# GIN pass: order of ScalarE's and VectorE's operations inside a pipeline step, and fixed addresses for VectorE's selections and statistics

## The chip, the cores and the metric

The kernel runs on one NeuronCore of a Trainium2 chip. The metric is the device time of one execution in microseconds (us); lower is better. TensorE does the matrix products, ScalarE and VectorE the elementwise work, GpSimd the indirect gathers and one subtraction, SyncE issues most DMAs.

## The reference

Two graph layers over 50000 nodes and 50000 edges, sorted by destination, feature width 256, all in float32. The change touches only the first layer:

```
e   = edge_attr @ W_edge + b_edge            # 50000 x 128 @ 128 x 256
msg = relu(x[src] + e)
agg = segment_sum(msg, dst)                  # 50000 x 256
h   = (1 + eps) * x + agg
h   = relu(h @ W1 + b1) @ W2 + b2            # two dense layers 256 x 256
h   = batchnorm(h over all nodes), relu
x1  = layernorm(x + h)
```

Then three graph convolutions with symmetric degree normalisation, a residual and a second layer norm. They are other passes of the kernel, with code that the change leaves alone.

## The kernel before

The program is a sequence of passes, each a block with one instruction stream per engine: constants and a search for the edge range of each node tile, the GIN pass (`gin_pass`, the formula above up to the second dense layer, plus batch-norm statistics), the norm pass, two convolution passes and a last pass.

The GIN pass works on pairs of 128-node tiles: 196 pairs of 256 nodes (`NP`). Two pairs make a quad, whose edges lie in 5 blocks of 128 edges: the even pair brings 3 new blocks, the odd pair 2. For each pair q there are these operations, each on its own engine. "hi" and "lo" are the two parts into which a float32 operand is split so that TensorE can multiply with reduced-precision passes.

- ScalarE: `attr_hi` (rounded edge attributes), `edge_ps` bias (the edge bias written into PSUM, line 1015), `msg_hi` (rectified and rounded messages, L1023), `h0t_hi` (L1004), `h1t_hi` and `h1t` (two activations each, L986), `h2t` (two activations, L996).
- VectorE: `raw` (edge term plus gathered rows, L1080), `gin_select` (one-hot selection matrices, 3 instructions for an even and 4 for an odd pair, L551), `msg_lo` (L1114), `h0` (L1071; the profile names it h), `h0t_lo` (L1100), `h1t_lo` (L1093), `bn_stats` (two instructions, L1106). Once for 4 quads, at the head of a group of 8 steps, it also builds the table of gather indices and places (`table`).
- GpSimd: five gathers of `rows` for a quad (L488) and `attr_lo` for each pair (L920).
- TensorE: `agg_ps` (messages summed by selection matrices, L565), `edge_ps` (L951), `h1t_ps` and `h2t_ps` (dense layers, L585).

The order is written by hand as a software pipeline. `pipeline` (L115) runs steps; in step k an engine executes, one after the other, the operations written in `step(at)`, and `at(lag)` gives the pair q = k - lag, or nothing outside 0 to 195. So an operation in `at(5)` works on pair k - 5 in step k. Each engine executes its stream in the order written; between engines there are only semaphores, which count finished operations. `pair.done()` is "this pair's operation has finished", `pair.before(2)` is "that of the pair two earlier has", which is how double buffers are freed. The steps of the first three groups (24 steps) and of the last groups are unrolled with constant addresses; the 160 in between run in a hardware loop, where addresses depend on a register.

The lags are the same on all engines: in one step k VectorE and ScalarE both meet `at(8)` and `at(10)`, and VectorE's `raw`, `at(4)`, is of the pair k - 4, which is the pair that ScalarE's bias, `at(2)` with `rows_added` and `pair.before(2)`, waits for.

TensorE's order in a step is agg `at(6)`, edge `at(3)`, h1 `at(9)`, h2 `at(11)`; it is not changed. Line 986's first activation waits for `h1_done` of its own pair and for `h2_done` of the pair two earlier, which is TensorE's last product of the step before.

Of the kernel before, what the change touches and what calls it, by code (L numbers as in the profile page):

```python
# [20 lines left out]
P = 128  # L21
D = 256
# [24 lines left out]
GROUP = 8  # L47
# [10 lines left out]
ALU = mybir.AluOpType  # L58
ACT = mybir.ActivationFunctionType
# [9 lines left out]
SPLIT = ("w_edge", "w1", "w2", "g1", "g2", "g3")  # L69

# [91 lines left out]
def constants(nc, keep, dram):  # L162

    c = keep
    with ExitStack() as stack:
        m = Memory(nc, stack)
        weights_in = m.sem("weights_in")
        pool_done = c["pool_done"]
        dve_done = m.sem("const_dve_done")
# [14 lines left out]
        with nc.Block() as block:  # L184

            @block.sync
            def _(sp):
                def load(out, in_):
                    sp.dma_start(out, in_).then_inc(weights_in, 16)

                load(c["w_edge"][:], dram["w_edge"][:, :])
                for name in ("w1", "w2", "g1", "g2", "g3"):
                    load(wide[name][:], dram[name].rearrange("(c p) m -> p c m", p=P))
                for name in ("b1", "b2", "gamma", "beta"):
                    for h in range(2):
                        load(c[name][:, h:h + 1], dram[name][h * P:(h + 1) * P].rearrange("(p o) -> p o", o=1))
                sp.wait_ge(weights_in, 16 * (6 + 8))
# [33 lines left out]
            def _(dve):  # L231
# [15 lines left out]
                dve.wait_ge(weights_in, 16 * (6 + 8))  # L247
# [30 lines left out]
def search(nc, keep, dram):  # L278
# [7 lines left out]
    with ExitStack() as stack:  # L286
# [23 lines left out]
        chain = m.sem("search_chain")  # L310
        looked = m.sem("search_looked")

        with nc.Block() as block:
# [21 lines left out]
            def _(dve):  # L335
# [12 lines left out]
                dve.wait_ge(chain, 3)  # L348
                nc.vector.tensor_scalar(upto[:], limit[:], rows[:, COLS:COLS + 1], None, ALU.is_le).then_inc(chain, 1)
                dve.wait_ge(chain, 4)  # L350
# [3 lines left out]
                dve.wait_ge(chain, 6)  # L354
                nc.vector.tensor_reduce(broken[:, 7:8], falls[:], AX.X, ALU.add).then_inc(chain, 1)
                dve.wait_ge(looked, LIMITS)
# [3 lines left out]
                dve.wait_ge(chain, 8)  # L360
                nc.vector.tensor_reduce(count[0:NQ], less[0:NQ], AX.X, ALU.add).then_inc(chain, 1)
                dve.wait_ge(chain, 9)
                nc.vector.tensor_tensor(partly[0:NQ], count[0:NQ], found[0:NQ, :, COLS + 2], ALU.mult)\
                    .then_inc(chain, 1)
                dve.wait_ge(chain, 10)
                nc.vector.tensor_tensor(before[0:NQ], partly[0:NQ], found[0:NQ, :, COLS + 1], ALU.add)\
                    .then_inc(chain, 1)
                dve.wait_ge(chain, 11)
                nc.vector.tensor_scalar(rel[0:NQ], before[0:NQ, 1:LIMITS], before[0:NQ, 0:1], None, ALU.subtract)\
                    .then_inc(chain, 1)  # L370
                dve.wait_ge(chain, 12)
# [4 lines left out]
                dve.wait_ge(chain, 13)  # L376
                nc.vector.tensor_reduce(nbroken[:], broken[:], AX.X, ALU.add).then_inc(chain, 1)
                dve.wait_ge(looked, LIMITS + 1)
                nc.vector.tensor_scalar(c["starts"][0:1, 0:NQ], start_row, 0.0, float(E), ALU.max, ALU.min)
                dve.wait_ge(looked, LIMITS + 2)  # L380
                nc.vector.tensor_scalar(c["fast"][:], broken_sum, 0.0, None, ALU.is_equal).then_inc(chain, 1)
                dve.wait_ge(chain, 15)
# [5 lines left out]
            @block.tensor  # L388
            def _(pe):
                pe.wait_ge(chain, 5)  # L390
# [4 lines left out]
                pe.wait_ge(chain, 11)  # L395
                nc.tensor.matmul(start_row, before[0:NQ, 0:1], c["ident"][0:NQ, 0:NQ],
                                 start=True, stop=True).then_inc(looked, 1)
                pe.wait_ge(chain, 14)
                nc.tensor.matmul(broken_sum, c["ones"][:], nbroken[:], start=True, stop=True).then_inc(looked, 1)
# [145 lines left out]
def select_matrices(nc, c, pair, select):  # L545


    for b in range(FIRST + pair.odd):
        tiles = [j for j in range(2) if b in tile_blocks(pair, j)]
        first, end = tiles[0] * P, (tiles[-1] + 1) * P  # L550
        last = nc.vector.tensor_scalar(select[:, b, first:end],  # L551
                                       c["iota32"][:, pair.odd * PAIR + first:pair.odd * PAIR + end],
                                       c["place"][:, bass.ds(pair.quad, 1), pair.odd + b], None, ALU.is_equal)
    return last
# [275 lines left out]
def gin_pass(nc, keep, dram):  # L830
# [3 lines left out]
    with ExitStack() as stack:  # L834
# [24 lines left out]
        after = m.sb("place_after", [P, GROUP_QUADS, BLOCKS])  # L859
        windows_in = m.sem("windows_in")  # L860
# [22 lines left out]
        with nc.Block() as block:  # L883
# [89 lines left out]
            def _(act):  # L973
# [3 lines left out]
                def step(at):  # L977
                    if pair := at(10):
# [20 lines left out]
                    if pair := at(8):  # L999
                        b = pair.slot % 2  # L1000
                        act.wait_ge(h0_done, pair.done())
                        if pair.has(2):
                            act.wait_ge(h1_done, pair.before(2))
                        nc.scalar.copy(h0t_hi[:, b], h0[:, b]).then_inc(h0_rounded, 1)  # L1004
                    if pair := at(2):
                        b = pair.slot % 2
                        act.wait_ge(loaded[pair.place], pair.group_landed(2))
                        if pair.has(2):
                            act.wait_ge(edge_done, pair.before(2))
                        nc.scalar.copy(attr_hi[:, b, 0:pair.new * P], attr[:, pair.place, 0:pair.new * P]).then_inc(attr_rounded, 1)  # L1010
                    if pair := at(2):
                        b = pair.slot % 2
                        if pair.has(2):
                            act.wait_ge(rows_added, pair.before(2))
                        nc.scalar.copy(edge_ps[:, b, 0:pair.new], c["b_edge"][:].rearrange("p (o d) -> p o d", o=1)
                                       .broadcast_to([P, pair.new, D])).then_inc(biased, 1)
                    if pair := at(5):
                        b = pair.slot % 2
                        act.wait_ge(rows_added, pair.done())
                        half, blocks = pair.quad_slot % 2, slice(*pair.blocks)  # L1020
                        if pair.has(pair.block_life):
                            act.wait_ge(agg_done, pair.before(pair.block_life))
                        nc.scalar.activation(msg_hi[:, half, blocks], raw[:, b, 0:pair.new], ACT.Relu).then_inc(msg_rounded, 1)  # L1023
# [4 lines left out]
            def _(dve):  # L1028
# [35 lines left out]
                def step(at):  # L1064
                    if pair := at(7):
# [17 lines left out]
                    if pair := at(5):  # L1083
                        b, s = pair.slot % 2, pair.slot
                        if pair.has(2):
                            dve.wait_ge(agg_done, pair.before(2))
                        select_matrices(nc, c, pair, select[:, b]).then_inc(select_done, 1)
# [7 lines left out]
                    if pair := at(8):  # L1095
                        b = pair.slot % 2
                        dve.wait_ge(h0_rounded, pair.done())
                        if pair.has(2):
                            dve.wait_ge(h1_done, pair.before(2))
                        nc.vector.tensor_tensor(h0t_lo[:, b], h0[:, b], h0t_hi[:, b].bitcast(F32),  # L1100
                                                ALU.subtract).then_inc(h0_split, 1)
# [7 lines left out]
                    if pair := at(5):  # L1109
                        b = pair.slot % 2  # L1110
                        half, blocks = pair.quad_slot % 2, slice(*pair.blocks)

                        dve.wait_ge(msg_rounded, pair.done())
                        nc.vector.scalar_tensor_tensor(out=msg_lo[:, half, blocks], in0=raw[:, b, 0:pair.new],  # L1114
                                                       scalar=0.0, in1=msg_hi[:, half, blocks].bitcast(F32), op0=ALU.max, op1=ALU.subtract)\
                            .then_inc(msg_split, 1)
# [575 lines left out]
def gnn(nc, dram):  # L1692
    with ExitStack() as stack:
# [5 lines left out]
        for name in ("x1", "ga", "gb", "base"):  # L1699
# [20 lines left out]
            "rows_in": m.sem("rows_in"), "pool_done": m.sem("pool_done"), "spare": m.sb("spare", [P, 3]),  # L1720
# [54 lines left out]
```

## Time and profile before

| | |
|---|---|
| time, median of 3 runs | 3885.6 us (3884.53 to 3885.89) |
| the profiled execution: its own time / its span | 3893.69 us / 3891.9 us |
| busy, share of the span | TensorE 84%, ScalarE 77%, VectorE 76%, GpSimd 67% |
| constants and search, until the first `raw` | about 0 to 77 us |
| GIN pass | about 77 to 1303 us |
| norm pass | about 1303 to 1820 us |
| convolutions 1 and 2, last pass | about 1820 to 3892 us |

The profiled execution is 8.1 us longer than the median. Busy shares over the whole span say little here, since the passes have different limits; the GIN pass has to be read for itself. In a timeline a row's idle time in square brackets is that of the engine just before the instruction, with the engine that released it; "issue" there means that the profile shows no releaser. Durations include the time in which a result is written, so instructions that follow one another without a gap start less than one duration apart.

### The profile page before, as it was taken

Reading aid. Unit: us, or ns where it says so; the run is one execution under the profiler, and the core shown is the slowest. Engines: PE = TensorE matmul, PEld = TensorE weight load, DVE = VectorE, ACT = ScalarE, POOL = GpSimd, SP = SyncE. Lnnn points to the kernel's source line nnn. Section 1 sums busy time; section 2 is a strip of 40 time slices with the busy share of each in tenths; the row PEclk is TensorE's granted clock in tenths of the full one; section 3 lists DMA queues with packets and bytes.
Section 4 is the critical chain, followed back from the end, with each engine's and each line's share of the span. In section 5 each row is a group of like instructions: output and inputs, shape, how many; then the busy total and the mean of one; then the engine's idle time right before and its main releaser. Section 6 shows DMA issues by size and latency. Waiting matters only on the chain. (4 is left out here: it accounts for less than half of the span.)

```text
span 3891.9 us, 91900 instructions
## 1 busy us (share of the span) xinstructions
PE 3258.0 (84%) x25918; PEld 3171.7 (81%) x25918; DVE 2957.0 (76%) x8173; ACT 2978.3 (77%) x6203; POOL 2607.5 (67%) x2663
## 2 busy tenths in 40 slices
PE   3998888889889544444999999799999979999997
PEld 2888888888888434343999999799999979999997
DVE  4888988998998677775666666466666658888887
ACT  1777777777777487785888888587888759999999
POOL 4666666666665366664777777577777757777773
PEclk7999999999999755556999999999999989999999
DMA  3555555555554399996777777577777769999996
GB/s 94 155 152 152 151 155 156 156 153 150 157 151 135 120 344 340 331 336 221 238 240 235 240 234 239 172 236 236 239 238 235 239 196 293 300 302 299 298 297 213
DMA packets 729629, 858.88 MB, mean 221 GB/s; under 512 B 136335, under 2 KB 616234, under 8 KB 729520
## 3 DMA queue, kind: packets, MB, share of 16 engines
q1 hardware_dynamic: 632218, 652.14, 52.0%
q0 software_dynamic: 94080, 205.08, 19.2%
q10 hardware_dynamic: 3222, 0.43, 0.1%
q8 instruction: 42, 0.69, 0.1%
q14 instruction: 67, 0.55, 0.0%
HBM read 639.00 MB, written 257.52 MB: 230 GB/s over the span
## 5 line engine op out<-in xcount | busy, mean ns | idle before, releaser
L488 POOL DMA_INDIRECT rows<-x_in,node_i x490 | 551.4, 1125 | 165.0 <-issue 126.9
L488 POOL DMA_INDIRECT rows<-gb_scratch,node_i x490 | 501.9, 1024 | 199.7 <-issue 133.2
L488 POOL DMA_INDIRECT rows<-x_scratch,node_i x490 | 500.0, 1020 | 188.9 <-issue 132.3
L488 POOL DMA_INDIRECT rows<-ga_scratch,node_i x490 | 500.2, 1021 | 177.4 <-issue 132.6
L504 DVE TENSOR_SCALAR gcn_select<-iota,place 128x256 fp32r<-128x256 f32 (+2 forms) x980 | 364.6, 372 | 211.6 <-ACT gcn_rows_hi L1487 207.8
L520 PE MATMUL gcn_agg_ps<-gcn_select,gcn_rows_hi 128*128 128x256 f32 (+2 forms) x1960 | 502.4, 291 | 17.2 <-DVE gcn_rows_lo L1458 17.2
L534 PE MATMUL gcn_h_ps<-g_hi,gcn_agg_hi 128*128 128x256 f32 x1568 | 459.2, 293 | 64.4 <-ACT gcn_h_ps L1473 62.2
L520 PE MATMUL gcn_agg_ps<-gcn_select,gcn_rows_lo 128*128 128x256 f32 (+2 forms) x1960 | 484.1, 288 | 0.0
L1449 DVE TENSOR_TENSOR gcn_agg_lo<-gcn_agg_ps,gcn_agg_hi 128x1024 fp32r<-128x1024 f32 x196 | 240.0, 1225 | 281.2 <-ACT gcn_agg_hi L1481 281.2
L534 PE MATMUL gcn_h_ps<-g_lo,gcn_agg_hi 128*128 128x256 f32 x1568 | 448.4, 286 | 0.0
L534 PE MATMUL gcn_h_ps<-g_hi,gcn_agg_lo 128*128 128x256 f32 x1568 | 447.9, 286 | 0.0
L920 POOL TENSOR_TENSOR attr_lo<-attr,attr_hi 128x384 fp32r<-128x384 f32 x196 | 263.3, 1344 | 263.4 <-ACT attr_hi L1010 261.3
L565 PE MATMUL agg_ps<-gin_select,msg_hi 128*128 128x256 f32 (+1 forms) x1372 | 331.7, 281 | 124.6 <-DVE msg_lo L1114 124.6
L986 ACT ACTIVATE h1t_hi<-h1t_ps,b_sb 128x256 fp32r<-128x256 f32 x392 | 164.4, 470 | 352.9 <-issue 275.5
L1201 POOL TENSOR_SCALAR hot_node<-iota,node_in_tile 128x128 bf16<-128x128 f16 x490 | 286.2, 604 | 216.1 <-PE deg_ps L1256 152.3
L1458 DVE TENSOR_TENSOR gcn_rows_lo<-rows,gcn_rows_hi 128x256 fp32r<-128x256 f32 x980 | 405.7, 414 | 0.0
L520 PEld LDWEIGHTS gcn_agg_ps<-gcn_select,gcn_rows_hi 128*128 128x128 f32 x1960 | 374.6, 191 | 17.7 <-DVE gcn_rows_lo L1458 17.7
L1487 ACT CAST gcn_rows_hi<-rows 128x1280 fp32r<-128x1280 f32 x196 | 247.4, 1262 | 184.8 <-DMA rows<-x_scratch,node_i 100.6
L565 PEld LDWEIGHTS agg_ps<-gin_select,msg_hi 128*128 128x128 f32 x1372 | 263.4, 192 | 144.5 <-DVE msg_lo L1114 111.3
L520 PEld LDWEIGHTS gcn_agg_ps<-gcn_select,gcn_rows_lo 128*128 128x128 f32 x1960 | 375.9, 192 | 0.0
L534 PEld LDWEIGHTS gcn_h_ps<-g_hi,gcn_agg_hi 128*128 128x128 f32 x1568 | 301.5, 192 | 75.2 <-issue 73.7
L1473 ACT ACTIVATE gcn_h_ps<-gb_sb,root_degree 128x256 f32<-128x256 f32 x784 | 327.9, 464 | 25.0 <-ACT gcn_h L1494 4.4
(197 smaller groups left out, 12356.4 us busy)
## 6 DMA issues: line engine op xcount, KB each, us to landing
own<-x_t_in SPq DMA_DIRECT2D x196, 256.0 KB
h_scratch<-h2t SPq DMA_DIRECT2D x196, 256.0 KB, 2.5
h2t_in<-h_scratch SPq DMA_DIRECT2D x98, 512.0 KB, 5.4
x_sb<-x_in SPq DMA_DIRECT2D x98, 512.0 KB, 7.1
x_scratch<-x SPq DMA_DIRECT2D x98, 512.0 KB, 5.6
gcn_own<-x_scratch SPq DMA_DIRECT2D x98, 512.0 KB, 4.4
ga_scratch<-gcn_h SPq DMA_DIRECT2D x98, 512.0 KB, 3.3
gcn_own<-ga_scratch SPq DMA_DIRECT2D x98, 512.0 KB
```

What stands on the lines that cost most here:

```text
L488: pool.indirect_dma_start(out=c["rows"][0:n, slot, b], out_offset=None, in_=source[:, :], in_offset=bass.IndirectOffsetOnAxis(ap=c["node"] ...
L504: last = nc.vector.tensor_scalar(select[:, b, 0:end - first], c["iota32"][:, first:end], c["place"][:, bass.ds(quad.q, 1), b], None, ALU.i ...
L520: last = nc.tensor.matmul(out[:, h, first:end], rows[:, b, k, h * P:(h + 1) * P], select[:, b, k, 0:end - first], start=False, stop=k == B ...
L534: last = nc.tensor.matmul(out[:, j], tile_columns(a[:, h], j), w[:, h], start=False, stop=n == len(terms) - 1, skip_group_check=layer is None)
L565: last = nc.tensor.matmul(out[:, h, first:end], rows[:, pair.odd + b, h * P:(h + 1) * P], select[:, b, first:end], start=h == 0 and b == 0 ...
L920: nc.gpsimd.tensor_tensor(attr_lo[:, q % 2, 0:columns], attr[:, q % GROUP, 0:columns], attr_hi[:, q % 2, 0:columns].bitcast(F32), ALU.subt ...
L986: last = nc.scalar.activation(out[:, b, h], h1t_ps[:, h], ACT.Relu, bias=c["b1"][:, h:h + 1])
L1201: last = nc.gpsimd.tensor_scalar(hot_node[:, quad % 2, b], c["iota16"][:, 0:P], node_in_tile[:, quad, b:b + 1], None, ALU.is_equal)
L1449: nc.vector.tensor_tensor(agg_lo[:, b], agg_ps[:, b], agg_hi[:, b].bitcast(F32), ALU.subtract)\
L1458: last = nc.vector.tensor_tensor(rows_lo[:, b, k], c["rows"][:, s, k], rows_hi[:, b, k].bitcast(F32), ALU.subtract)
L1473: last = nc.scalar.activation(h_ps[:, quad.b, j], bias[:], ACT.Identity, scale=c["root"][:, quad.tile(j)])
L1487: nc.scalar.copy(rows_hi[:, b], c["rows"][:, s]).then_inc(rows_rounded, 1)
```

## The change

ScalarE's order inside a step was h1t, h2t, h0t_hi, attr_hi, bias, msg_hi (lags 10, 12, 8, 2, 2, 5). It becomes msg_hi, attr_hi, bias, h0t_hi, h1t, h2t (5, 2, 2, 8, 10, 12).

VectorE's order was h0, raw, select, h1t_lo, h0t_lo, bn_stats, msg_lo (7, 4, 5, 10, 8, 13, 5). It becomes select, msg_lo, h0, raw, h0t_lo, h1t_lo, bn_stats (5, 5, 7, 4, 8, 10, 13).

Selections read their places from a small tile `near`, filled once for a group of 8 pairs by one copy from the table; statistics go to `stats_near` and are copied to `bn_stats` once for a group. So the selections and statistics have constant addresses inside the hardware loop. Each copy has a wait on VectorE's own earlier instructions. The waits of the reordered operations are unchanged. To have semaphores for the copies, two semaphores of the constants and the search are shared (their wait values get an offset); that code does the same work as before.

```diff
# ScalarE, in step(at); the same blocks stood in the order 10, 12, 8, 2, 2, 5
+if pair := at(5):
+    act.wait_ge(rows_added, pair.done())
...
+    nc.scalar.activation(msg_hi[:, half, blocks], raw[:, b, 0:pair.new], ACT.Relu).then_inc(msg_rounded, 1)
+if pair := at(2):
...
+    nc.scalar.copy(attr_hi[:, b, 0:pair.new * P], ...).then_inc(attr_rounded, 1)
+if pair := at(2):
+    if pair.has(2):
+        act.wait_ge(rows_added, pair.before(2))
+    nc.scalar.copy(edge_ps[:, b, 0:pair.new], ...).then_inc(biased, 1)
+if pair := at(8):
+    act.wait_ge(h0_done, pair.done())
...
+    nc.scalar.copy(h0t_hi[:, b], h0[:, b]).then_inc(h0_rounded, 1)
 if pair := at(10):      # h1t_hi, h1t
 if pair := at(12):      # h2t
```

```diff
# VectorE, in step(at)
+if pair := at(5):
+    if pair.has(2):
+        dve.wait_ge(agg_done, pair.before(2))
+    if pair.place == 0:
+        if pair.has(1):
+            dve.wait_ge(select_done, pair.before(1))
+        dve.wait_ge(table_steps, (pair.group + 1) * TABLE_STEPS)
+        nc.vector.tensor_copy(near[:], c["place"][:, bass.ds(pair.group * GROUP_QUADS, GROUP_QUADS), :])\
+            .then_inc(near_ready, 1)
+        dve.wait_ge(near_ready, pair.group + 1)
+    select_matrices(nc, c, pair, select[:, b], near).then_inc(select_done, 1)
+if pair := at(5):       # msg_lo, waits for msg_rounded of its pair; stood last
 if pair := at(7):       # h0
 if pair := at(4):       # raw
+if pair := at(8):       # h0t_lo, waits for h0_rounded of its pair; stood behind h1t_lo
 if pair := at(10):      # h1t_lo, waits for h1_ready of its pair
 if pair := at(13):
     dve.wait_ge(h2_ready, pair.done())
+    if pair.place == 0 and pair.has(GROUP):
+        dve.wait_ge(stats_moved, pair.group)
     for h in range(2):
-        last = nc.vector.bn_stats(c["bn_stats"][:, h, bass.ds(pair.q, 1), :],
+        last = nc.vector.bn_stats(stats[:, h, pair.place:pair.place + 1, :],
                                   h2t[:, pair.slot, h, 0:nodes])
+    if pair.place == GROUP - 1 or pair.last():
+        dve.wait_ge(stats_done, pair.done())
+        nc.vector.tensor_copy(c["bn_stats"][:, :, bass.ds(pair.group * GROUP, pairs), :],
+                              stats[:, :, 0:pairs, :]).then_inc(stats_moved, 1)
```

## Rows read from the trace of the kernel before

**Rows 1.** Busy time by stretch, middle of the GIN pass: start:end, then engines, clock, DMA.

```profile
500.00:900.00 400.00, 356.78 (x2921) 350.39 (x2921) 358.12 (x733) 284.20 (x642) 272.93 (x226) 0.99 0.52 154
```

**Rows 2.** Waits, 100 to 1280 us: who waited for whom, us, times, longest.

```profile
ACT h1t_hi L986 <- issue: 262.4, 149, 5.1
...
PE agg_ps L565 <- DVE msg_lo L1114: 121.4, 95, 1.9
```

**Rows 3.** Timeline of all engines in the loop, 700 to 712 us: start, us, what.

```profile
703.90 1.62 DVE L1114 SCALAR_TENSOR_TENSOR msg_lo<-raw,msg_hi 128x512 fp32r<-128x512 f32 x1 [0.33 <-ACT msg_hi L1023]
703.95 1.01 POOL L920 TENSOR_TENSOR attr_lo<-attr,attr_hi 128x384 fp32r<-128x384 f32 x1
703.98 0.28 PE L585 MATMUL h2t_ps<-h1t_hi,w_lo 128*128 128x256 f32 x1
704.34 0.84 ACT L986 ACTIVATE h1t_hi<-h1t_ps,b_sb 128x256 fp32r<-128x256 f32 x2 [0.48 <-issue]
705.07 0.84 ACT L986 ACTIVATE h1t<-h1t_ps,b_sb 128x256 f32<-128x256 f32 x2
...
705.57 0.33 PE L565 MATMUL agg_ps<-gin_select,msg_hi 128*128 128x128 f32 x1 [1.31 <-DVE msg_lo L1114]
```

**Rows 4.** Timeline of VectorE alone in the loop, 500 to 510 us.

```profile
499.97 1.04 DVE L551 TENSOR_SCALAR gin_select<-iota,place 128x128 fp32r<-128x128 f32 x4
...
506.12 0.73 DVE L1071 SCALAR_TENSOR_TENSOR h<-own,self_w,agg_ps 128x512 f32<-128x512 f32 x1
506.78 0.68 DVE L1080 TENSOR_TENSOR raw<-edge_ps,rows 128x512 f32<-128x512 f32 x1
507.38 0.80 DVE L551 TENSOR_SCALAR gin_select<-iota,place 128x256 fp32r<-128x256 f32 x3
508.10 0.68 DVE L1093 TENSOR_TENSOR h1t_lo<-h1t,h1t_hi 128x512 fp32r<-128x512 f32 x1
508.70 0.68 DVE L1100 TENSOR_TENSOR h0t_lo<-h,h0t_hi 128x512 fp32r<-128x512 f32 x1
509.30 0.74 DVE L1106 BATCH_NORM_STATS2 bn_stats<-h2t 128x256 f32 x2
509.96 0.94 DVE L1114 SCALAR_TENSOR_TENSOR msg_lo<-raw,msg_hi 128x768 fp32r<-128x768 f32 x1
```

**Rows 5.** Timeline of VectorE, 90 to 260 us: ramp and unrolled steps.

```profile
95.23 0.95 DVE L1080 TENSOR_TENSOR raw<-edge_ps,rows 128x768 f32<-128x768 f32 x1
...
99.48 1.46 DVE L551 TENSOR_SCALAR gin_select<-iota,place 128x256 fp32r<-128x256 f32 x3
...
207.60 0.69 DVE L1114 SCALAR_TENSOR_TENSOR msg_lo<-raw,msg_hi 128x512 fp32r<-128x512 f32 x1 [0.32 <-ACT msg_hi L1023]
```

**Rows 6.** Timeline of ScalarE in the ramp and in the loop.

```profile
96.22 0.80 ACT L1015 COPY edge_ps<-b_edge_sb 128x768 f32<-128x768 f32 x1 [2.85 <-DVE raw L1080]
96.96 0.62 ACT L1023 ACTIVATE msg_hi<-raw 128x512 fp32r<-128x512 f32 x1
...
507.18 0.65 ACT L1004 CAST h0t_hi<-h 128x512 fp32r<-128x512 f32 x1
507.69 0.44 ACT L1010 CAST attr_hi<-attr 128x256 fp32r<-128x256 f32 x1
507.99 0.63 ACT L1015 COPY edge_ps<-b_edge_sb 128x512 f32<-128x512 f32 x1
```

**Rows 7.** Timeline of GpSimd in the ramp and in the loop.

```profile
98.56 1.70 POOL L920 TENSOR_TENSOR attr_lo<-attr,attr_hi 128x384 fp32r<-128x384 f32 x2
...
508.21 1.77 POOL L920 TENSOR_TENSOR attr_lo<-attr,attr_hi 128x256 fp32r<-128x256 f32 x1 [2.57 <-ACT attr_hi L1010]
```

**Rows 8.** Groups of VectorE's instructions: 130 to 230 (unrolled: first form constant addresses), 500 to 900 us.

```profile
L1106 DVE BATCH_NORM_STATS2 bn_stats<-h2t 128x6 f32<-128x256 f32 x20 | 7.4, 411 | 0.0
...
L1106 DVE BATCH_NORM_STATS2 bn_stats<-h2t 128x256 f32 x128 | 47.6, 412 | 0.0
```

**Rows 9.** Busy time by stretch, half a microsecond behind a gap of TensorE.

```profile
197.50:198.00 0.50, 0.50 (x4) 0.50 (x4) 0.50 (x2) 0.50 (x1) 0.50 (x1) 0.50 0.52 197
```

More of the change, by code:

```diff
@@ L69 @@
 SPLIT = ("w_edge", "w1", "w2", "g1", "g2", "g3")
+WEIGHTS_LANDED = 16 * (6 + 8)
+CONSTANT_STEPS = len(SPLIT) + 10
 class Pair:
@@ L166, in constants @@
         m = Memory(nc, stack)
-        weights_in = m.sem("weights_in")
+        weights_in = c["weights_in"]
         pool_done = c["pool_done"]
-        dve_done = m.sem("const_dve_done")
+        dve_done = c["early_steps"]
         iota_i = m.sb("iota_i", [P, QUAD], I32)
@@ L245, in _ @@
                 nc.vector.tensor_copy(c["iota32"][:], iota_i[:])
-                dve.wait_ge(weights_in, 16 * (6 + 8))
+                dve.wait_ge(weights_in, WEIGHTS_LANDED)
                 for name in SPLIT:
@@ L309, in search @@
         pool_done = c["pool_done"]
-        chain = m.sem("search_chain")
-        looked = m.sem("search_looked")
+        chain, first_step = c["early_steps"], CONSTANT_STEPS
+        looked, first_look = c["weights_in"], WEIGHTS_LANDED
         with nc.Block() as block:
@@ L389, in _ @@
             def _(pe):
-                pe.wait_ge(chain, 5)
+                pe.wait_ge(chain, first_step + 5)
                 for t, eighth in enumerate(EIGHTHS):
@@ L542, in tile_blocks, with select_matrices @@
     return range(max(t - 1, 0) - pair.odd, t + 2 - pair.odd)
-def select_matrices(nc, c, pair, select):
+def select_matrices(nc, c, pair, select, near):
     for b in range(FIRST + pair.odd):
@@ L552, in select_matrices @@
                                        c["iota32"][:, pair.odd * PAIR + first:pair.odd * PAIR + end],
-                                       c["place"][:, bass.ds(pair.quad, 1), pair.odd + b], None, ALU.is_equal)
+                                       near[:, pair.quad_slot, pair.odd + b:pair.odd + b + 1], None, ALU.is_equal)
     return last
@@ L859, in gin_pass @@
         after = m.sb("place_after", [P, GROUP_QUADS, BLOCKS])
+        near = m.sb("place_near", [P, GROUP_QUADS, BLOCKS])
+        stats = m.sb("stats_near", [P, 2, GROUP, 6])
+        near_ready = m.sem("near_ready")
+        stats_moved = m.sem("stats_moved")
         windows_in = m.sem("windows_in")
@@ L977, in step @@
                 def step(at):
+                    if pair := at(5):
+                        b = pair.slot % 2
+                        act.wait_ge(rows_added, pair.done())
+                        half, blocks = pair.quad_slot % 2, slice(*pair.blocks)
+                        if pair.has(pair.block_life):
+                            act.wait_ge(agg_done, pair.before(pair.block_life))
+                        nc.scalar.activation(msg_hi[:, half, blocks], raw[:, b, 0:pair.new], ACT.Relu).then_inc(msg_rounded, 1)
+                    if pair := at(2):
+                        b = pair.slot % 2
+                        act.wait_ge(loaded[pair.place], pair.group_landed(2))
+                        if pair.has(2):
+                            act.wait_ge(edge_done, pair.before(2))
+                        nc.scalar.copy(attr_hi[:, b, 0:pair.new * P], attr[:, pair.place, 0:pair.new * P]).then_inc(attr_rounded, 1)
+                    if pair := at(2):
+                        b = pair.slot % 2
+                        if pair.has(2):
+                            act.wait_ge(rows_added, pair.before(2))
+                        nc.scalar.copy(edge_ps[:, b, 0:pair.new], c["b_edge"][:].rearrange("p (o d) -> p o d", o=1)
+                                       .broadcast_to([P, pair.new, D])).then_inc(biased, 1)
+                    if pair := at(8):
+                        b = pair.slot % 2
+                        act.wait_ge(h0_done, pair.done())
+                        if pair.has(2):
+                            act.wait_ge(h1_done, pair.before(2))
+                        nc.scalar.copy(h0t_hi[:, b], h0[:, b]).then_inc(h0_rounded, 1)
                     if pair := at(10):
@@ L998, in step @@
                         last.then_inc(h2_ready, 1)
[L999 to L1023, printed above, removed]
                 pipeline(act, step)
@@ L1064, in step @@
                 def step(at):
+                    if pair := at(5):
+                        b, s = pair.slot % 2, pair.slot
+                        if pair.has(2):
+                            dve.wait_ge(agg_done, pair.before(2))
[8 more added lines that the diff above has]
+                    if pair := at(5):
+                        b = pair.slot % 2
+                        half, blocks = pair.quad_slot % 2, slice(*pair.blocks)
+                        dve.wait_ge(msg_rounded, pair.done())
+                        nc.vector.scalar_tensor_tensor(out=msg_lo[:, half, blocks], in0=raw[:, b, 0:pair.new],
+                                                       scalar=0.0, in1=msg_hi[:, half, blocks].bitcast(F32), op0=ALU.max, op1=ALU.subtract)\
+                            .then_inc(msg_split, 1)
                     if pair := at(7):
@@ L1082, in step @@
                             .then_inc(rows_added, 1)
-                    if pair := at(5):
-                        b, s = pair.slot % 2, pair.slot
+                    if pair := at(8):
+                        b = pair.slot % 2
+                        dve.wait_ge(h0_rounded, pair.done())
                         if pair.has(2):
-                            dve.wait_ge(agg_done, pair.before(2))
-                        select_matrices(nc, c, pair, select[:, b]).then_inc(select_done, 1)
+                            dve.wait_ge(h1_done, pair.before(2))
+                        nc.vector.tensor_tensor(h0t_lo[:, b], h0[:, b], h0t_hi[:, b].bitcast(F32),
+                                                ALU.subtract).then_inc(h0_split, 1)
                     if pair := at(10):
@@ L1094, in step @@
                             .then_inc(h1_split, 1)
[L1095 to L1101, printed above, removed]
                     if pair := at(13):
@@ L1104, in step @@
                         nodes = TAIL if pair.last() else PAIR
+                        if pair.place == 0 and pair.has(GROUP):
+                            dve.wait_ge(stats_moved, pair.group)
                         for h in range(2):
-                            last = nc.vector.bn_stats(c["bn_stats"][:, h, bass.ds(pair.q, 1), :],
+                            last = nc.vector.bn_stats(stats[:, h, pair.place:pair.place + 1, :],
                                                       h2t[:, pair.slot, h, 0:nodes])
                         last.then_inc(stats_done, 1)
[L1109 to L1116, printed above, removed]
+                        if pair.place == GROUP - 1 or pair.last():
+                            pairs = pair.place + 1
+                            dve.wait_ge(stats_done, pair.done())
+                            nc.vector.tensor_copy(c["bn_stats"][:, :, bass.ds(pair.group * GROUP, pairs), :],
+                                                  stats[:, :, 0:pairs, :]).then_inc(stats_moved, 1)
                 pipeline(dve, step, begin)
```

34 lines of the change are left out of this document (17 added, 17 removed).

## The prediction

> **What bounds the kernel now.** The change touches only the GIN pass, so I read first the busy time by stretch inside it. From 500 to 900 us TensorE is busy 89% and VectorE 90% of the time, ScalarE 71%, GpSimd 68%, and TensorE's clock is 0.99 of its full level [rows 1]. No engine is full, so something else sets the length of a step. The groups of instructions give that length: 128 statistics instructions, two for a step, lie in these 400 us, so 64 steps and 6.25 us each [rows 8]; the edges of the window can hide most of a step, and I work with 6.2.
>
> The waits come second. TensorE stands 121 us in all before its first message product, for VectorE's msg_lo. ScalarE stands 262 us before the first h1t activation without a named releaser [rows 2]. The timeline names it, which is why I read that third: the last product of TensorE's step starts at 703.98 and lasts 0.28, and ScalarE's h1t_hi starts at 704.34, just behind it; TensorE's next step begins at 705.57, just behind the end of msg_lo at 705.52 [rows 3]. So two waits lie in one ring: end of TensorE's step, ScalarE's h1t, h2t, h0t_hi, attr_hi, bias, msg_hi, then VectorE's msg_lo, then TensorE's next step but one. msg_hi and msg_lo stand last in their engines' steps, and that is what TensorE waits for.
>
> **The change part by part.**
>
> *ScalarE and VectorE, messages first.* msg_hi and msg_lo become available some microseconds earlier, and the ring above goes slack. If nothing else ended late, up to 121 us would come back. What is late next has to be read from the new orders with the waits that stay. In one step k three things now stand one behind the other on two in-order engines:
>
> - ScalarE's bias waits for VectorE's raw of the same step (it did before too). Behind it on ScalarE are now h0t_hi and the four h1t activations. Before, both stood ahead of it.
> - VectorE's h0t_lo waits for that h0t_hi, and VectorE's h1t_lo for that h1t. Behind these on VectorE are bn_stats and the whole next step's select, msg_lo, h0 and raw.
> - raw of the next step again holds up ScalarE's bias.
>
> That closes a ring once per step: raw(k), bias(k), h0t_hi(k), h1t(k), h1t_lo(k), bn_stats, select(k+1), msg_lo, h0, raw(k+1). In the old order h0t_hi and h1t stood ahead of the bias, so no such ring existed; this is the step on which the forecast rests. That the bias does wait for raw the ramp shows: raw starts at 95.23 and lasts 0.95, and the bias starts at 96.22 after 2.85 of idleness charged to raw [rows 5, 6]. The hand-over costs 0.04.
>
> Its length, from start to start where two operations follow on one engine:
>
> - VectorE [rows 4]: h1t_lo 0.60 (508.10 to 508.70); bn_stats 0.66 (509.30 to 509.96); select 0.72 with three instructions (507.38 to 508.10) and 1.04 less 0.1 of overlap, so 0.94, with four, mean 0.83; h0 0.66 (506.12 to 506.78); raw to its end 0.68 or 0.95 [rows 5], mean 0.81. msg_lo: undisturbed 0.69 long with 512 columns [rows 5] and 0.94 with 768 [rows 4], less 0.08 of overlap, mean 0.73. Sum 4.29.
> - ScalarE [rows 3, 6]: bias 0.74 with 768 columns (96.22 to 96.96), 0.63 less 0.1 with 512, mean 0.63; h0t_hi 0.51 (507.18 to 507.69); h1t from the first start to the last end 1.57 (704.34 to 705.07 and 0.84). Sum 2.71.
> - Two hand-overs of 0.04: 0.08.
>
> Together 7.08 us for a step. The table (seven small operations and their waits) stands at the head of every eighth step, also in the ring. No row of mine prices it singly; VectorE's busy time bounds it: 358.1 us in 64 steps are 5.60 a step [rows 1, 8], against 0.60 (h0t_lo) + 4.29 and the excess of the long msg_lo, 0.93 in every other step (1.62 against 0.69, [rows 3, 5]), 0.47 a step. That leaves 0.24; I take 0.15 and keep 0.10 to 0.24.
>
> *The copies.* One copy to near and one of the statistics in eight steps, each behind a wait for VectorE's own previous instruction. Nearest rows are the small ends: raw's hand-over of 0.04 and the shortest operations of VectorE here, 0.6 to 0.7. Between 0.1 and 1.4 for both together in eight steps; I take 0.7, as they are far smaller than those operations but carry waits. That is 0.09 a step (0.01 to 0.18).
>
> *Fixed addresses.* In the unrolled steps the statistics have constant addresses already: 411 ns there, 412 in the loop [rows 8]. VectorE's operations in the loop follow each other without a gap [rows 4], so what the register work costs lies beside running instructions. I cost it at nothing, from -0.1 to 0 a step; in the new order VectorE waits for ScalarE, and that covers it even more.
>
> *GpSimd's attr_lo beside VectorE.* Now the 512-column msg_lo takes 1.62 instead of 0.69 when attr_lo starts 0.05 later and lasts 1.01 [rows 3]: VectorE stood until GpSimd was done. The other way round attr_lo takes 1.77 when it starts in the middle of h1t_lo and h0t_lo, which follow each other [rows 7, 4]: GpSimd stood until bn_stats. So whoever comes into a closed row of such instructions waits to its end. In the new order attr_hi follows msg_hi on ScalarE; counted from the end of h1t, h2t and msg_hi take until about 1.3 and attr_hi until 1.7, so attr_lo comes at about 1.75. VectorE then is inside select (1.3 to 2.1) with msg_lo at once behind. If selections belong to that kind of instruction, attr_lo waits until msg_lo is over and then runs beside h0 and raw, and msg_lo has its 0.73. Rows speak for it: three selections took 1.46 instead of 0.72 from 99.48 on, while attr_lo ran until 100.26 [rows 5, 7]. I take 0 here and keep 0 to 0.47.
>
> The Trainium skill says the same in "SBUF — State Buffer", section "Who interferes with whom": an instruction of VectorE in a two-port mode or with two SBUF inputs and one of GpSimd exclude each other for its whole length, and who issues first decides. By that rule attr_lo is harmless only if VectorE's run has begun; were it to begin first, the sum would be that of the second rival.
>
> *The sum.* 7.08 + 0.15 + 0.09 = 7.32 us a step against 6.2, so 1.12 more. The ring is whole from about step 10 (first h1t) to step 199 (last raw), 190 steps: +213 us. The profiled execution of 3893.7 us becomes 4107; the median lies 8.1 below it, 4099. Waits that I can't lay out only add, so I say 4105. Other passes don't change. SyncE's loads and stores and GpSimd's gathers wait for h0, h2t and raw, which come at the slower step, and have more time than now.
>
> Where this leaves TensorE: about 5.1 us of products in 7.3, so some 2 us of idleness in each step, now before h1t_ps and for ScalarE's h1t.
>
> **The rivals.**
>
> 1. *The messages were the only bound* (faster). TensorE's 121 us before the message products go [rows 2], and the time is 3893.7 - 8.1 - 121 = 3765. It decides if VectorE's road from raw through ScalarE's three operations and back to the next raw is shorter than 6.2. For it: that wait is real and its cause is removed. Against it: the parts of that road come to 7.08 without one gap. It needs an error in my reading of the order. A ring that I have over-counted by 1.1 gives no difference. That the fixed addresses do nothing is part of my forecast.
> 2. *GpSimd gets in first* (slower than forecast). If attr_lo comes between bn_stats and select or the selections don't hold it off, VectorE stands 0.47 a step as now, up to 0.93 if in each step instead of every other: 190 times these are +89 to +177, so 4190 to 4280. For it: GpSimd also carries the gathers, whose end shifts attr_lo. Against: attr_hi's place.
> 3. *TensorE's clock.* Behind the gap that ended at 195.4 the granted clock was 0.50, the 1.2 GHz level, at 197.5 [rows 9], though not behind most gaps of that kind, as 0.99 over the pass shows [rows 1]. The Trainium skill's "TensorE: Matmul & The Clock Gate" also has a lower level for an engine little used. With 2 us of idleness a step it can fall often. At half clock the 5.1 us become about 9 to 10, TensorE would be the bound, and 190 times 1.7 to 2.7 more are 4430 to 4620. Short falls are absorbed: a step has 2 us of slack, and TensorE's products are wanted only when the next h1t starts.
>
> **How the numbers follow.** Forecast 0.74, with a range of its own of 4070 to 4180 (table, copies and half of GpSimd's interference). Rival 2 has 0.14, rival 3 0.05, rival 1 0.04, an over-counted ring without a difference 0.02, and 0.01 for one just short of that on the faster side. The range to hold the time 8 times in 10 reaches into rival 2: 4050 to 4230. About 0.2% can be told from no change: faster 0.04, within it 0.02, slower 0.94 (rounding the last cases).
>
> **What would show it.** In the GIN pass a step of about 7.3 us; VectorE idle before h0t_lo for ScalarE's h0t_hi by about 1.2 us and before h1t_lo for h1t by about 0.9 in each step (now some tenths in some steps); ScalarE idle before the bias for raw; hardly any wait of TensorE for msg_lo, but some 400 us before h1t_ps for h1t; mean msg_lo near 0.8 instead of 1.24. Mean statistics of 412 ns unchanged. Wrong would be: a step under 7 us (the ring is not closed), msg_lo still near 1.2 (rival 2), a granted clock well under 0.9 with TensorE nearly full (rival 3), or a change outside the GIN pass.

## The result and the profile after

The changed kernel takes 4153.4 us (median of 8 runs, 4149.8 to 4158.9) against 3885.7 us beside it (8 runs): ratio 1.0687, 95% interval 1.0675 to 1.0698. It is 268 us slower, where 219 more (4105) were forecast.

Nearly all of it lies in the GIN pass. ScalarE's first activation of the norm pass (zt) marks that pass's start; it stands in the timelines of ScalarE of the kernel before and of the changed one:

```profile
1330.43 2.93 ACT L1222 ACTIVATE zt<-h2t_in,bn_c,bn_a 128x512 f32<-128x512 f32 x4 [1.78 <-DVE bn_c L1296]
```

```profile
1598.08 2.93 ACT L1242 ACTIVATE zt<-h2t_in,bn_c,bn_a 128x512 f32<-128x512 f32 x4 [1.79 <-DVE bn_c L1316]
```

It starts 267.7 us later, of the 269.5 us between the spans of the two profiled executions (3891.9 and 4161.4). Busy time of the changed kernel by stretch (start:end, length, TensorE, weight loads, VectorE, ScalarE, GpSimd, clock, DMA), and its group of statistics:

```profile
500.00:900.00 400.00, 313.67 (x2373) 305.29 (x2372) 286.65 (x608) 230.27 (x522) 196.94 (x182) 0.91 0.43 124
```

```profile
L1129 DVE BATCH_NORM_STATS2 stats_near<-h2t 128x6 f32<-128x256 f32 x104 | 38.8, 415 | 0.0
```

52 steps of 7.7 us now stand where 64 of about 6.2 stood [rows 1, 8], and no engine is near full: VectorE fell from 90% to 72%, TensorE from 89% to 78%. The waits of the changed kernel between 100 and 1500 us (who waited for whom: us, times, longest):

```profile
ACT edge_ps L1001 <- DVE raw L1106: 591.7, 185, 5.7
...
PE h1t_ps L587 <- ACT h1t L1017: 289.0, 149, 4.9
DVE h0t_lo L1114 <- ACT h0t_hi L1008: 244.5, 185, 1.5
...
DVE h1t_lo L1121 <- ACT h1t L1017: 142.7, 182, 0.9
```

TensorE's wait for msg_lo [rows 2] is gone from the list; that part of the change did what it was to do. In its place ScalarE waits for raw (185 times) and VectorE for ScalarE's h0t_hi (185) and h1t (182), once in each step; TensorE is waited for by neither, apart from 0.2 us: two in-order engines that wait for each other in turn. The timelines of VectorE and of ScalarE show one round:

```profile
717.03 0.69 DVE L1121 TENSOR_TENSOR h1t_lo<-h1t,h1t_hi 128x512 fp32r<-128x512 f32 x1 [0.78 <-ACT h1t L1017]
717.64 0.75 DVE L1129 BATCH_NORM_STATS2 stats_near<-h2t 128x6 f32<-128x256 f32 x2
718.30 0.80 DVE L553 TENSOR_SCALAR gin_select<-iota,place_near 128x256 fp32r<-128x256 f32 x3
719.02 0.95 DVE L1088 SCALAR_TENSOR_TENSOR msg_lo<-raw,msg_hi 128x768 fp32r<-128x768 f32 x1
719.88 0.74 DVE L1097 SCALAR_TENSOR_TENSOR h<-own,self_w,agg_ps 128x512 f32<-128x512 f32 x1
720.54 0.69 DVE L1106 TENSOR_TENSOR raw<-edge_ps,rows 128x512 f32<-128x512 f32 x1
722.43 0.69 DVE L1114 TENSOR_TENSOR h0t_lo<-h,h0t_hi 128x512 fp32r<-128x512 f32 x1 [1.21 <-ACT h0t_hi L1008]
723.90 0.69 DVE L1121 TENSOR_TENSOR h1t_lo<-h1t,h1t_hi 128x512 fp32r<-128x512 f32 x1 [0.78 <-ACT h1t L1017]
...
731.18 0.69 DVE L1121 TENSOR_TENSOR h1t_lo<-h1t,h1t_hi 128x512 fp32r<-128x512 f32 x1 [0.78 <-ACT h1t L1017]
```

```profile
721.26 0.59 ACT L1001 COPY edge_ps<-b_edge_sb 128x512 f32<-128x512 f32 x1 [2.50 <-DVE raw L1106]
721.79 0.61 ACT L1008 CAST h0t_hi<-h 128x512 fp32r<-128x512 f32 x1
722.31 0.83 ACT L1017 ACTIVATE h1t_hi<-h1t_ps,b_sb 128x256 fp32r<-128x256 f32 x2
723.03 0.83 ACT L1017 ACTIVATE h1t<-h1t_ps,b_sb 128x256 f32<-128x256 f32 x2
```

raw ends at 721.23 and the bias starts at 721.26; h0t_hi ends at 722.40 and h0t_lo starts at 722.43; h1t ends at 723.86 and h1t_lo starts at 723.90. From one h1t_lo to the next but one, 717.03 to 731.18, pass 14.15 us: 7.08 a step.

Not every step is that short. Eight steps take 61.3 us (h1t_lo at 692.07 and at 753.37 in the timeline of VectorE), 4.7 more than eight times 7.08. First the step with the table, VectorE and then GpSimd:

```profile
692.07 0.69 DVE L1121 TENSOR_TENSOR h1t_lo<-h1t,h1t_hi 128x512 fp32r<-128x512 f32 x1 [0.78 <-ACT h1t L1017]
692.68 0.75 DVE L1129 BATCH_NORM_STATS2 stats_near<-h2t 128x6 f32<-128x256 f32 x2
...
694.78 1.01 DVE L553 TENSOR_SCALAR gin_select<-iota,place_near 128x128 fp32r<-128x128 f32 x4
695.70 2.11 DVE L1088 SCALAR_TENSOR_TENSOR msg_lo<-raw,msg_hi 128x512 fp32r<-128x512 f32 x1
697.74 0.73 DVE L1097 SCALAR_TENSOR_TENSOR h<-own,self_w,agg_ps 128x512 f32<-128x512 f32 x1
...
753.37 0.69 DVE L1121 TENSOR_TENSOR h1t_lo<-h1t,h1t_hi 128x512 fp32r<-128x512 f32 x1 [0.78 <-ACT h1t L1017]
```

```profile
695.24 0.96 POOL L490 DMA_INDIRECT rows<-x_in,node_i  x1 [0.30 <-issue]
696.23 1.02 POOL L926 TENSOR_TENSOR attr_lo<-attr,attr_hi 128x384 fp32r<-128x384 f32 x1
...
704.02 0.75 POOL L926 TENSOR_TENSOR attr_lo<-attr,attr_hi 128x256 fp32r<-128x256 f32 x1 [6.77 <-ACT attr_hi L996]
```

bn_stats to select is 2.10 instead of 0.66: the table costs 1.44. msg_lo to h0 is 2.04 instead of 0.61: GpSimd costs 1.43, and msg_lo ends at 697.81, 0.56 behind attr_lo's end. In the next step three selections that start at 703.59 last 1.28 instead of 0.80 across the attr_lo of 704.02: 0.5 more. And the step with the copies:

```profile
670.52 0.74 DVE L1129 BATCH_NORM_STATS2 stats_near<-h2t 128x6 f32<-128x256 f32 x2
671.40 0.21 DVE L1135 COPY bn_stats<-stats_near 128x96 f32 x1
671.66 0.18 DVE L1079 COPY place_near<-place 128x20 f32 x1
671.87 1.18 DVE L553 TENSOR_SCALAR gin_select<-iota,place_near 128x256 fp32r<-128x256 f32 x3
```

bn_stats to select is 1.35 instead of 0.66: the two copies with their waits cost 0.69. The selections behind them lose another 0.38. In all: table 1.44, copies 0.69, GpSimd about 2.4 (with 0.07 at one more select), 4.5 of the 4.7. GpSimd's part shows in the mean of msg_lo, the changed kernel's groups from 500 to 900 us: 1.01 us over both forms, (27.8 + 24.7) / 52.

```profile
L1088 DVE SCALAR_TENSOR_TENSOR msg_lo<-raw,msg_hi 128x512 fp32r<-128x512 f32 x26 | 27.8, 1069 | 0.0
...
L1088 DVE SCALAR_TENSOR_TENSOR msg_lo<-raw,msg_hi 128x768 fp32r<-128x768 f32 x26 | 24.7, 950 | 0.0
```

### The profile page after: what moved, and what is told of

Same layout as the page of the kernel before. It is cut to its first block and busy times, and to the rows that moved or that the text cites. A ratio compares the mean times of both kernels' runs of the same rounds, so it can differ in the third digit from the quotient of the medians.

```text
span 4161.4 us, 91258 instructions
## 1 busy us (share of the span) xinstructions
PE 3347.9 (80%) x25918; PEld 3253.2 (78%) x25918; DVE 2942.7 (71%) x8223; ACT 2977.8 (72%) x6203; POOL 2534.3 (61%) x2663
## 5 line engine op out<-in xcount | busy, mean ns | idle before, releaser
L490 POOL DMA_INDIRECT rows<-x_in,node_i x490 | 517.9, 1057 | 327.6 <-DVE raw L1106 173.9
L1001 ACT COPY edge_ps<-b_edge_sb 128x768 f32<-128x768 f32 x196 | 136.6, 697 | 611.4 <-DVE raw L1106 611.4
L587 PE MATMUL h1t_ps<-h0t_hi,w_hi 128*128 128x256 f32 x784 | 257.5, 328 | 301.8 <-ACT h1t L1017 301.6
L926 POOL TENSOR_TENSOR attr_lo<-attr,attr_hi 128x384 fp32r<-128x384 f32 x196 | 221.9, 1133 | 435.6 <-ACT attr_hi L996 433.4
L587 PEld LDWEIGHTS h1t_ps<-h0t_hi,w_hi 128*128 128x128 f32 x784 | 167.9, 214 | 330.8 <-DVE h0t_lo L1114 212.5
```

Source lines behind the costliest of these rows:

```text
L490: pool.indirect_dma_start(out=c["rows"][0:n, slot, b], out_offset=None, in_=source[:, :], in_offset=bass.IndirectOffsetOnAxis(ap=c["node"] ...
L587: last = nc.tensor.matmul(out[:, m], w[:, h, m * P:(m + 1) * P], a[:, h], start=n == 0, stop=n == len(terms) - 1)
L926: nc.gpsimd.tensor_tensor(attr_lo[:, q % 2, 0:columns], attr[:, q % GROUP, 0:columns], attr_hi[:, q % 2, 0:columns].bitcast(F32), ALU.subt ...
```

## The experiments

The theory: the slowdown is the ring raw, bias, h0t_hi, h1t, h1t_lo, bn_stats, select, msg_lo, h0, raw. The rivals: the copies and fixed addresses, h1t too late in ScalarE's step for TensorE whatever the bias does, TensorE's lower clock, VectorE's new order alone. Each run is compared with the kernel before on the same chip (3888.0 for the first four, 3884.3 for the last four; 3885.7 beside the changed kernel). So a difference from the changed kernel's 4153.4 holds to some 3 us.

**Fixed addresses and copies alone.**

```diff
-ScalarE msg_hi, attr_hi, bias, h0t_hi, h1t, h2t
+ScalarE h1t, h2t, h0t_hi, attr_hi, bias, msg_hi
-VectorE select, msg_lo, h0, raw, h0t_lo, h1t_lo, bn_stats
+VectorE h0, raw, select, h1t_lo, h0t_lo, bn_stats, msg_lo
```

> Old orders on ScalarE and VectorE, with the selections and statistics at fixed addresses and their two copies. Ring theory (the slowdown is the ring raw, bias, h0t_hi, h1t, h1t_lo, bn_stats, select, msg_lo, h0, raw that the new orders close): no ring, so the time before plus the copies, which measured 0.69 us in 8 steps behind statistics: 0 to 17 us more, 3886 to 3903. If the register work had been on the path, up to 50 us less, 3836. If the fixed addresses or their waits caused the slowdown: near 4153.

Measured 3890.7, ratio 1.0006 (0.9995 to 1.0016): no difference, and none of the slowdown. It is the fixed addresses and the copies together that change nothing here. The statistics last 411 ns, as before.

**New orders alone**, the kernel before with only its blocks reordered.

```diff
-ScalarE h1t, h2t, h0t_hi, attr_hi, bias, msg_hi
+ScalarE msg_hi, attr_hi, bias, h0t_hi, h1t, h2t
-VectorE h0, raw, select, h1t_lo, h0t_lo, bn_stats, msg_lo
+VectorE select, msg_lo, h0, raw, h0t_lo, h1t_lo, bn_stats
```

> New orders, with the addresses from registers as before and without the copies. Ring theory: the slowdown stays, less the copies' 0.09 us a step: 4153 - 17 = 4136 (4125 to 4153). Theory that the copies and their waits cost the time: near 3886.

Measured 4135.5, ratio 1.0633 (1.0615 to 1.0651). The orders carry 248 of the 268 us; the other 20 are the copies with the fixed addresses, give or take 8 by the two intervals. The trace of the changed kernel has 0.69 for the copies in eight steps, 16 in all.

**The bias last**, the changed kernel with one block of ScalarE moved.

```diff
-msg_hi, attr_hi, bias, h0t_hi, h1t, h2t
+msg_hi, attr_hi, h0t_hi, h1t, h2t, bias
```

> The changed kernel with one block of ScalarE moved: the bias behind h2t, at the end of the step. Ring theory: the ring is cut, nothing waits for raw before the next step's messages, and VectorE becomes the bound with 4.9 us of own work a step, 0.27 for table and copies and 0.3 to 0.5 of GpSimd: about 5.5 us against 6.2 before and 7.66 in the changed kernel, so 3886 - 190 x 0.7 = 3755 (3730 to 3830), faster than both. Rival, that h1t and h2t stand too late in ScalarE's step for TensorE, or that TensorE's lower clock (0.91) costs the time: h1t and h2t are still behind the messages, so 4100 or more.

Measured 3754.8, ratio 0.9658 (0.9642 to 0.9674): 399 us faster than the changed kernel and 3.4% faster than before, by the place of one operation of 0.6 to 0.8 us. Three views of it: its stretch; its waits (100 to 1200 us), where this one was 591.7 us in the changed kernel; its group of the statistics' copy, 500 to 900 us:

```profile
500.00:900.00 400.00, 394.54 (x3317) 391.98 (x3316) 395.47 (x847) 328.24 (x730) 284.64 (x255) 1.00 0.61 174
```

```profile
ACT edge_ps L1028 <- DVE raw L1106: 84.3, 121, 2.2
```

```profile
L1135 DVE COPY bn_stats<-stats_near 128x96 f32 x9 | 16.6, 1841 | 1.3
```

TensorE and VectorE are both 99% busy and the step is 5.5 us. h1t still stands behind the messages, attr_hi and h0t_hi; only the bias, some 0.6 us of work, has left its front, while a step became 2.2 us shorter. That speaks against "h1t too late for TensorE"; the next run and the one with raw first leave h1t where the changed kernel has it. The copy of the statistics lasts 1.84 us instead of 0.21: at 645.01 it runs until 646.85, across two attr_lo that follow each other from 645.06 to 646.77.

**The bias in the middle**, a dose of the same.

```diff
-msg_hi, attr_hi, bias, h0t_hi, h1t, h2t
+msg_hi, attr_hi, h0t_hi, bias, h1t, h2t
```

> The changed kernel with ScalarE's bias moved by one place, behind h0t_hi. Ring theory: the ring loses exactly h0t_hi's 0.51 us a step, 190 x 0.51 = 97: 4153 - 97 = 4056 (4035 to 4080). Rival that late h1t or the clock costs the time: no difference from 4153, as the place of h1t is the same.

Measured 4032.6, ratio 1.0372 (1.0355 to 1.039): 121 us less than the changed kernel, just below the stated range, and 24 more than the 97 expected for h0t_hi. h1t has the changed kernel's place, so this gain too is not one of h1t's place. Three of its groups of VectorE, 500 to 900 us:

```profile
L1114 DVE TENSOR_TENSOR h0t_lo<-h,h0t_hi 128x512 fp32r<-128x512 f32 x57 | 44.9, 787 | 0.0
...
L1121 DVE TENSOR_TENSOR h1t_lo<-h1t,h1t_hi 128x512 fp32r<-128x512 f32 x57 | 39.5, 692 | 90.2 <-ACT h1t L1017 90.2
...
L1088 DVE SCALAR_TENSOR_TENSOR msg_lo<-raw,msg_hi 128x512 fp32r<-128x512 f32 x29 | 19.8, 684 | 0.0
```

h0t_lo has no idle time before it: it has left the ring and lies beside ScalarE's bias and h1t. The 512-column msg_lo is back at 684 ns, and GpSimd's interference has partly moved to h0t_lo (787 instead of 694), where it costs nothing. That fits the 24 us; it was not separated by a run.

**ScalarE's new order with VectorE's old one.**

```diff
-VectorE select, msg_lo, h0, raw, h0t_lo, h1t_lo, bn_stats
+VectorE h0, raw, select, h1t_lo, h0t_lo, bn_stats, msg_lo
```

> The changed kernel with VectorE back in its old order (h0, raw, select, h1t_lo, h0t_lo, bn_stats, msg_lo); ScalarE keeps the new one. Ring theory: raw, bias, h0t_hi, h1t on ScalarE, then h1t_lo 0.60, h0t_lo 0.60, bn_stats 0.66, msg_lo 0.73, h0 0.66, raw 0.81 on VectorE still close a ring: 2.79 + 4.06 = 6.85, with 0.27 for table and copies and 0 to 0.3 for GpSimd 7.1 to 7.4 against 6.2: 190 times that is 4060 to 4115. Rival, that VectorE's new order is the cause: near 3886.

Measured 4135.7, ratio 1.065 (1.0632 to 1.0667). VectorE's new order is not the cause: ScalarE's alone gives 251 of the 268 us. But the time is 20 us above the stated range. VectorE and GpSimd in the step with the table:

```profile
502.10 0.69 DVE L1106 TENSOR_TENSOR h1t_lo<-h1t,h1t_hi 128x512 fp32r<-128x512 f32 x1 [1.96 <-ACT h1t L1017]
...
505.66 1.67 DVE L1053 SCALAR_TENSOR_TENSOR node<-window,valid 128x20 f32<-128x20 f32 x1
...
512.56 0.69 DVE L1106 TENSOR_TENSOR h1t_lo<-h1t,h1t_hi 128x512 fp32r<-128x512 f32 x1 [2.06 <-ACT h1t L1017]
...
519.56 0.69 DVE L1106 TENSOR_TENSOR h1t_lo<-h1t,h1t_hi 128x512 fp32r<-128x512 f32 x1 [2.04 <-ACT h1t L1017]
```

```profile
506.26 1.03 POOL L926 TENSOR_TENSOR attr_lo<-attr,attr_hi 128x384 fp32r<-128x384 f32 x1
```

A plain step is 7.00 (512.56 to 519.56), near the 6.85 of the ring; the one with the table is 10.46. One 20-element operation of the table took 1.67 instead of 0.18 and ended 0.04 behind attr_lo. That is 0.19 a step. The 512-column msg_lo at 514.43 lasts 1.11 across an attr_lo too. Again it is GpSimd's term that was too small.

The old order on ScalarE with the new one on VectorE was not tried: there the bias would stand ahead of msg_hi and wait for raw, and raw would stand behind msg_lo, which waits for msg_hi; none of the three could run.

**raw first on VectorE**, a second cut of the same ring.

```diff
-select, msg_lo, h0, raw, h0t_lo, h1t_lo, bn_stats
+raw, select, msg_lo, h0, h0t_lo, h1t_lo, bn_stats
```

> The changed kernel with VectorE's raw moved to the head of its step, ScalarE as changed. Ring theory: select, msg_lo and h0 leave the ring and lie beside bias and h0t_hi: raw 0.81 + 2.79 + h1t_lo 0.60 + bn_stats 0.66 + 0.27 = 5.1, shorter than VectorE's own 5.5, so the time of the kernel with the bias last, 3755 (3735 to 3800). Rival, that ScalarE's order (bias, h0t_hi, h1t behind each other) is by itself too late for TensorE: 4000 or more.

Measured 3789.8, ratio 0.9753 (0.9737 to 0.9769), within the range. ScalarE's order is the bad one here and the kernel is still faster than before: not the place of h1t but the closed road made the time. It stands 35 us above the bias-last kernel; one of its groups of VectorE, 500 to 900 us:

```profile
L1114 DVE TENSOR_TENSOR h0t_lo<-h,h0t_hi 128x512 fp32r<-128x512 f32 x70 | 75.7, 1081 | 0.0
```

h0t_lo lasts 1081 ns in the mean instead of 0.69 us, in a VectorE that is 99% busy. The long ones lie across attr_lo: h0t_lo of 604.97 ends at 606.82, attr_lo runs from 605.24 to 606.26. That fits the 35 us; no run tried it by itself.

**A small attr_lo.** The changed kernel with GpSimd's subtraction cut down.

```diff
-columns = (FIRST if q % 2 == 0 else BLOCKS - FIRST) * P
+columns = (FIRST if q % 2 == 0 else BLOCKS - FIRST) * P if q < 2 else 16
```

> The changed kernel with GpSimd's attr_lo cut to 16 columns from the third pair on (the rest of it is not computed). GpSimd's subtraction held up VectorE by 2.36 us in 8 steps of the changed kernel, 0.295 a step: without it 4153 - 56 = 4097 (4085 to 4115), with mean msg_lo back at 0.82. Rival, that the gathers, not attr_lo, hold VectorE off: little changes, 4135 or more.

Measured 4101.9, ratio 1.0563 (1.0545 to 1.0581): 52 us less than the changed kernel, 0.27 a step. In its groups msg_lo is free again, with the gathers still there:

```profile
L1088 DVE SCALAR_TENSOR_TENSOR msg_lo<-raw,msg_hi 128x512 fp32r<-128x512 f32 x27 | 18.6, 687 | 0.0
```

Without GpSimd's interference the time is 4101.9, against the forecast 4105. How much of that closeness is luck is worked out below.

**The bias last, without copies.** New orders, addresses from registers.

```diff
-bias behind attr_hi
+bias behind h2t
-near, stats_near and their two copies
+place and bn_stats addressed by register, as before the change
```

> New orders with the bias behind h2t, addresses from registers as before and no copies. In the run with the bias last VectorE was busy 99% and the copy of the statistics took 1.84 us instead of 0.21, held off by GpSimd. Without the copies VectorE saves 0.69 to 2.2 us in 8 steps: 3755 - 17 to - 52, but GpSimd's subtraction may then stand before other operations: 3703 to 3755. If constant addresses were worth something in a full VectorE, it is slower than 3755.

Measured 3743.6, ratio 0.9638 (0.9622 to 0.9654), the fastest of all. Against the kernel with the bias last and copies (0.9642 to 0.9674) the intervals overlap, so the 0.2% between them is not shown. Its stretch:

```profile
500.00:900.00 400.00, 395.61 (x3341) 394.18 (x3339) 395.88 (x837) 330.24 (x735) 287.54 (x260) 1.00 0.61 175
```

Less came back than the 17 to 52 us expected for the copies. GpSimd's interference moved to the selections: the 256-column ones last 457 ns, and 361 in the kernel with the bias last and copies. Groups of VectorE, 500 to 900 us, of this run and then of that one:

```profile
L551 DVE TENSOR_SCALAR gin_select<-iota,place 128x256 fp32r<-128x256 f32 x148 | 61.9, 457 | 0.0
...
L1114 DVE BATCH_NORM_STATS2 bn_stats<-h2t 128x256 f32 x147 | 54.4, 408 | 0.0
```

```profile
L1129 DVE BATCH_NORM_STATS2 stats_near<-h2t 128x6 f32<-128x256 f32 x146 | 54.1, 410 | 0.0
...
L553 DVE TENSOR_SCALAR gin_select<-iota,place_near 128x256 fp32r<-128x256 f32 x146 | 46.7, 361 | 0.3
```

This run takes away copies and constant addresses together, so it can't price the addresses by itself. The groups can: with addresses from registers VectorE is idle for 0.0 us before all 147 statistics and they last as long, 408 against 410 ns. Nothing of the register work shows even where VectorE is 99% busy.

## Why the prediction was right in its direction, and where a step missed

- *TensorE's wait for msg_lo goes and something else ends later.* Right: that wait is no longer in the list, and the list is led by ScalarE's wait for raw.
- *The ring and its length.* Right: 7.08 forecast, 7.08 measured from 717.03 to 731.18. Two different cuts of it (3754.8 and 3789.8) take all the loss away, and a smaller cut takes part of it.
- *The waits in it.* VectorE before h0t_lo 1.2 forecast, 244.5 / 185 = 1.3 measured; before h1t_lo 0.9 forecast, 0.8 measured; TensorE before h1t_ps about 400 us for h1t forecast, 289 on its products and 99 on the weight loads; the weight loads wait another 205 us for h0t_lo, which was not named. Mean msg_lo was to fall near 0.8 and fell to 1.01; it was 1.29 before ((52.6 + 30.0) / 64 from 500 to 900 us), not 1.24. With a small attr_lo it is 0.82.
- *The table.* 0.15 a step taken, 1.44 / 8 = 0.18 measured, in the bounds.
- *The copies.* 0.09 taken; 0.69 / 8 = 0.09 in the trace, and 20 us (give or take 8) or 0.11 a step by the run without them and without fixed addresses.
- *Fixed addresses at nothing.* Right as far as it can be told: no run has them without the copies. Together they cost 2.7 us (-2 to 6) in the old order and 20 in the new, of which the copies' rows explain 16; and statistics last 411 ns with them, 412 without.
- *GpSimd beside VectorE.* This term of the sum was mis-sized: 0 was taken and 0 to 0.47 kept; it is 0.3 a step in the trace and 0.27 by the run with a small attr_lo. I had laid out the plain step. In two of eight steps attr_lo does come inside select and waits, as I said: the one of 718.84 lasts 1.73. The 384-column ones come later, behind the gathers, and in the plain steps they hold up nothing (713.99, 728.14). I had not laid out the step with the table, the one behind it and the one with the copies. There the engines meet at another point, and msg_lo or the selections stand. My rule, that whoever comes into a closed row waits, fails there: msg_lo of 695.70 had started 0.53 before attr_lo and still stood. That is rival 2's mechanism at a third to two thirds of rival 2's price. With it the sum is 7.64 a step.
- *The step of before and the number of steps.* 6.2 was right and 6.25 was the edges of the window: the table's first operation starts at 337.14 and, 14 groups of eight steps later, at 1033.14, 6.21 a step. In the changed kernel a step is 61.3 / 8 = 7.66, so 1.45 more, and the 268 us are 185 such steps. That is the number of ScalarE's waits for raw; 190 were 5 too many.
- *How near 4105 was.* In part luck. With a small attr_lo a step is 7.38 (317.54 to 1026.17, 12 groups), and 185 times 1.17 are 217, as measured (4101.9 less 3884.3 is 217.6). The forecast had 190 times 1.12 and rounded up by 6 for waits not laid out: 219. A step too short by 0.06 met 5 steps too many and the rounding.
- *TensorE's share.* The 5.1 us of products a step have no row behind them. [rows 1, 8] give 356.8 / 64 = 5.6, so the slack in 7.3 was 1.7 and not 2. Nothing in the sum hung on it, only rival 3's price.
- *TensorE's clock* (rival 3) did fall, to 0.91 over the pass, and cost nothing that shows. Stretches of the changed kernel, first a gap of TensorE:

```profile
676.00:678.00 2.00, 0.05 (x2) 0.07 (x1) 0.84 (x2) 2.00 (x6) 1.43 (x2) 1.00 0.68 221
678.00:680.00 2.00, 2.00 (x13) 2.00 (x14) 2.00 (x7) 1.47 (x4) 1.60 (x2) 0.75 0.52 149
680.00:682.00 2.00, 2.00 (x12) 2.00 (x11) 2.00 (x4) 0.00 (x0) 1.44 (x2) 0.50 0.54 176
```

At 680 TensorE runs at the 1.2 GHz level, 12 products in 2 us instead of 17 to 20. A gap of 2.08 us before 670.02 had no such fall behind it. VectorE's two steps around 680 take 14.2 us, as elsewhere, and it waits only for ScalarE. TensorE's own waits for h1t took the loss up: 2.08 us at 670.02, 1.95 at 677.97, 0.64 at 685.31. With the bias last TensorE is 99% busy and its clock is 1.00.

The Trainium skill, "SBUF — State Buffer", section "Who interferes with whom", names tensor_scalar, the operation of the selections, among those that can take the port pair shared with GpSimd. The trace agrees: the three of 703.59 took 1.28 instead of 0.80 across an attr_lo.

## What to carry to other kernels

When operations of in-order engines are reordered, follow each wait that stays through what now stands behind it: a pair of waits in opposite directions within one step makes a closed road. Its length, added up from the trace from start to start, is the least that a step can take, however idle all engines are. An operation that waits for the other engine's late work, as the bias does for raw, holds up all that stands behind it on its own engine; here it belonged at the end of the step. And lay out the long steps too, with tables and copies, since there the engines meet at other points of their steps.

## What the runs showed of the hardware

- An instruction of VectorE can stand for longer than GpSimd's operation lasts: msg_lo lasted 2.11 us although attr_lo started 0.53 behind it and lasted 1.02. Undisturbed it needs 0.6 us to the next start. Whether the gather that ran from 695.24 to 696.20 has a part in it stays open; with attr_lo small and the gathers kept the same operation lasted 0.69. Its end lies 0.56 behind attr_lo's, as it does in the kernel before (704.96 and 705.52) [rows 3].
- Which of the two waits does not follow from the order of their starts alone. attr_lo of 718.84 started 0.54 behind three selections and waited (1.73 us); attr_lo of 704.02 started 0.43 behind three selections, ran in its 0.75, and the selections stood. What decides was not tried.
- What GpSimd's subtraction costs hangs on where it meets VectorE: about 2.4 us in eight steps in the changed kernel. In the kernel with the bias last a copy of 0.21 us lasts 1.84, and with raw first h0t_lo lasts 1.08 in the mean.
